# A pre-norm block-attention and mixture-of-experts layer on one core: score rows padded to 128, the down product in two banks, a new order

## The chip, the cores and the metric

The kernel runs on one core of one Trainium2 chip. The metric is the time of one execution on the device, in microseconds. Lower is better.

## The reference

Eight sequences of 256 tokens and 256 features go through attention and then through a mixture of experts. Each part has a layer norm ahead of it and a residual around it.

```python
x = L0_attn_hidden_states                                   # (8, 256, 256) float32
x = x + attn(layernorm(x), Wq, Wk, Wv, Wo)
x = x + ffn(layernorm(x), router_gate, expert_gate_up, expert_down)

def attn(...):        # 16 heads of 16, blocks of 32 keys
    scores = einsum('bhsd,bhjkd->bhsjk', q, kb) * 0.25
    scores = where(diag_mask, -inf, scores)                 # later keys of the query's own block
    w = softmax(scores, axis=-1) * include                  # one softmax per key block; blocks up to the own one
    out = einsum('bhsjk,bhjkd->bhsd', w, vb) / (sum(w) + 1e-6)
    return merge(out) @ Wo.T

def ffn(...):         # 8 experts, the best 2 for each token, inner size 128
    probs = softmax(hs @ router_gate.T)
    scores, ids = top_k(probs, 2); scores = scores / sum(scores)
    h = up * silu(gate)                                     # gate, up = x @ expert_gate_up[e]
    out = sum over the 2 experts of score * (h @ expert_down[e])
```

## The kernel before, in words

The eight sequences, numbered 0 to 7, are staged one behind the other, and several of them are in work at once. All work is cut into units with a name, a sequence and an index: `gu2.3` is unit 3 of stage `gu` of sequence 2. Five strings (`SP_ORDER`, `ACT_ORDER`, `POOL_ORDER`, `DVE_ORDER`, `PE_ORDER`) list by hand in which order each engine takes its units. Each engine walks its own string and waits on semaphores where a unit needs something, so a unit that waits holds back all that is behind it on its engine. `BANKS` says which of the eight PSUM banks each TensorE unit uses; `deal()` reads it, and `wait_until_free` makes a unit wait until the bank's user before it has been drained.

A product in float32r is made of three products, high by high, low by high and high by low (`three_products`, line 762). The stages of one sequence on TensorE are:

- `xT` transposes the normed input; `q`, `k`, `v` are the projections (float32r).
- `A` makes raw scores in bfloat16 (lines 835 to 838) for the row maxima, `am` on VectorE takes the maxima (line 654), `ms` on GpSimd splits them, `mT` transposes them. SyncE stores them to memory and loads them back (`mS`).
- `stack` on SyncE loads the split q and k of a sequence from memory into `QS` and `KS`, in nine DMAs (line 393). There are two such pairs of tiles, so `stack5` waits until all `B` units of sequence 3 have been done, and `A5.0` waits until all of `stack5` has landed.
- `B` makes the scores with the maximum subtracted (lines 867 to 870), `ex` on ScalarE takes the exponent, `PV` multiplies with v in float32 (line 882), `o` on VectorE divides and sums.
- `oT` and `wo` are the output projection, `res` on VectorE adds the residual, `x2T` transposes the second norm's result, `rt` makes the router's logits, `tr` and `tp` on VectorE and `top` on GpSimd make the scores of the experts, as three bfloat16 parts.
- `sT` transposes the scores (line 910) to 24 rows, eight experts by three parts. `sS` on ScalarE copies them to `st_sb`, which has 24 partitions. `sb` multiplies `st_sb` with the selection table `sel`, also 24 partitions, so that each expert's score lies on all partitions (line 918: two products per unit, four units per sequence).
- `gu` are the gate and up products of an expert, `th`, `gd`, `hp`, `hs`, `hl` on ScalarE, VectorE and GpSimd make the hidden values from them, `dn` is the down product: eight units, one per expert, summed in PSUM. `dx` on VectorE adds the residual and SyncE stores the result.

The two halves of the tokens (`t`) of the down product share one bank before. Its first unit begins with a product of one row and 512 columns that writes zeros to the whole bank (line 938), and all products after it add to them:

```python
if k == 0:
    pe.matmul(bank[:, :], sel[0:1, 1, :], sel[0:1, 2:6, :].rearrange("r e n -> r (e n)"),
              start=True, stop=False)
```

Of the kernel before, what the change touches and what calls it, by code (L numbers as in the profile page):

```python
# [28 lines left out]
P = 128  # L29
NB = 8  # L30
S = 256
# [42 lines left out]
    sS0 vS3 ex2.0 th0.0-1 bS0.0-1 w0.10 th0.2 oS1 th0.3 hs0.0-1 th0.4 bS0.2 hs0.2 w0.11 hs0.3 th0.5 bS0.3 w0.12
    th0.6 xS4 hs0.4 th0.7 qS4 ex2.1 hs0.5-6 kS4 x2S1 w0.13 ex2.2 hs0.7 ex2.3-5 mS3 top1 ex2.6-7 sS1 bS1.0
    th1.0-1 hs1.0-1 vS4 oS2 th1.2 w0.14 th1.3 bS1.1-2 th1.4 hs1.2-4 th1.5 ex3.0 bS1.3 th1.6 xS5 ex3.1 th1.7 qS5
    hs1.5-6 kS5 x2S2 ex3.2 hs1.7 ex3.3-5 mS4 top2 ex3.6-7 sS2 bS2.0 th2.0-1 hs2.0-1 vS5 oS3 th2.2 bS2.1 th2.3
    bS2.2 th2.4 hs2.2-3 th2.5 hs2.4 ex4.0 bS2.3 th2.6 xS6 hs2.5 ex4.1 th2.7 hs2.6 qS6 kS6 hs2.7 x2S3 ex4.2-5 mS5
    top3 ex4.6-7 sS3 bS3.0 th3.0-1 hs3.0-1 vS6 oS4 th3.2 bS3.1 th3.3 bS3.2 th3.4 hs3.2-3 th3.5 hs3.4 ex5.0 bS3.3
    th3.6 xS7 hs3.5 ex5.1 th3.7 hs3.6 qS7 hs3.7 kS7 x2S4 ex5.2-5 mS6 top4 ex5.6-7 sS4 bS4.0 th4.0-1 hs4.0-1  # L80
    bS4.1 th4.2-3 oS5 hs4.2 bS4.2 th4.4 hs4.3 th4.5 hs4.4 ex6.0 bS4.3 th4.6 hs4.5 ex6.1 th4.7 x2S5 hs4.6 ex6.2
    hs4.7 ex6.3-5 mS7 top5 ex6.6 sS5 ex6.7 bS5.0 th5.0-1 hs5.0-1 bS5.1 th5.2-3 oS6 hs5.2 bS5.2 th5.4 hs5.3 vS7
    hs5.4 th5.5 ex7.0 bS5.3 th5.6 hs5.5 ex7.1 th5.7 x2S6 hs5.6 ex7.2 hs5.7 ex7.3-5 top6 ex7.6 sS6 ex7.7 bS6.0
# [8 lines left out]
    hl2.0 hp2.1 hl2.1 hp2.2-3 hl2.2-3 hp2.4 res3 hl2.4 hp2.5 hl2.5 hp2.6 hl2.6 hp2.7 qP6 hl2.7 kP6 ms5 top3
    hp3.0 hl3.0 hp3.1 hl3.1 hp3.2-3 hl3.2-3 hp3.4 res4 hl3.4 hp3.5 hl3.5 hp3.6-7 hl3.6-7 qP7 kP7 ms6 top4 hp4.0
    hl4.0 hp4.1 hl4.1 hp4.2 hl4.2 hp4.3 hl4.3 hp4.4 res5 hl4.4 hp4.5 hl4.5 hp4.6 hl4.6 hp4.7 hl4.7 ms7 top5
    hp5.0 hl5.0 hp5.1 hl5.1 hp5.2 hl5.2 hp5.3 hl5.3 hp5.4 hl5.4 res6 hp5.5 hl5.5 hp5.6 hl5.6 hp5.7 hl5.7 top6
    hp6.0 hl6.0 hp6.1 hl6.1 hp6.2 hl6.2 hp6.3 hl6.3 hp6.4 res7 hl6.4 hp6.5-6 hl6.5-6 hp6.7 hl6.7 top7 hp7.0
# [911 lines left out]
```

## Time and profile before

| | us |
|---|---|
| median of 3 runs | 432.23 |
| lowest and highest of the 3 | 428.66, 438.18 |
| the profiled execution | 430.11 |
| its span, first to last instruction | 428.3 |

| engine | busy us | share of the span |
|---|---|---|
| TensorE, matmul | 399.1 | 93% |
| TensorE, weight load | 375.9 | 88% |
| VectorE | 319.5 | 75% |
| ScalarE | 182.6 | 43% |
| GpSimd | 173.6 | 41% |

The profiled execution lies 1.8 us above its span: that is the time around the first and the last instruction. Times in the rows are counted from the start of the span. Matmuls are pipelined: one matmul is shown for longer than it holds up the next, so the cost of one is read from the distance between two starts.

### The profile page before, as it was taken

The numbers are of one execution on the slowest core, as the hardware profiler recorded it, in microseconds if no ns is written. First come the engines' busy times: TensorE is split into PE (matmuls) and PEld (weight loads), VectorE is DVE, ScalarE is ACT, GpSimd is POOL, SyncE is SP. The second block draws the span as 40 slices with busy tenths as digits, with TensorE's granted clock in tenths as the row PEclk, the third lists the DMA queues.
The fourth block names the chain that finished last, engine by engine and source line by source line (L and its number), as shares of the span: only waits on it lengthen the run. The fifth ranks groups of instructions, "written<-read, shape, count | busy, mean of one in ns | idle before, by whom it ended". The sixth has DMA issues, their size and how long they took to land.

```text
span 428.3 us, 10156 instructions
## 1 busy us (share of the span) xinstructions
PE 399.1 (93%) x3650; PEld 375.9 (88%) x3650; DVE 319.5 (75%) x882; ACT 182.6 (43%) x406; POOL 173.6 (41%) x318
## 2 busy tenths in 40 slices
...
GB/s 178 114 205 233 160 84 117 167 63 148 85 68 98 119 93 52 63 67 155 27 27 75 108 103 27 43 52 162 37 20 20 21 24 27 3 26 0 26 2 24
DMA packets 30120, 33.41 MB, mean 78 GB/s; under 512 B 2744, under 2 KB 24888, under 8 KB 29904
## 3 DMA queue, kind: packets, MB, share of 16 engines
...
## 4 chain that ended last, share of the span: by engine, by line
PE 79%; DVE 6%; DMA 6%; POOL 3%; SPq 3%; issue 2%; ACT 0%; DVEq 0%; POOLq 0%
PE bank L762 39%; PE bank L882 17%; DMA KS<-parts_d 3%; PE bank L867 3%; PE bank L835 3%; DMA x_sb<-x 3%; DVE nmax L654 3%; SPq L393 2%; PE bank L918 2%; PE bank L799 2%; PE bank L870 2%; PE bank L869 1%; PE bank L868 1%; PE bank L838 1%; PE bank L836 1%
## 5 line engine op out<-in xcount | busy, mean ns | idle before, releaser
L882 PE MATMUL bank<-VB,PT 128*128 128x68 f32 x768 | 94.0, 274 | 0.0
L882 PEld LDWEIGHTS bank<-VB,PT 128*128 128x128 f32 x768 | 90.2, 192 | 0.1
L468 ACT ACTIVATE PT<-bank 128x384 f32<-128x384 f32 x128 | 55.5, 489 | 78.2 <-PE bank L870 45.9
L586 POOL TENSOR_TENSOR hid<-gsil,ups 128x256 f32<-128x256 f32 x64 | 48.1, 755 | 98.9 <-DVE ups L746 95.1
L762 PE MATMUL bank<-x_h,wgu_h 128*128 128x256 f32 x256 | 76.0, 297 | 0.0
L762 PE MATMUL bank<-x_l,wgu_h 128*128 128x256 f32 x256 | 71.9, 281 | 0.0
L762 PE MATMUL bank<-x_h,wgu_l 128*128 128x256 f32 x256 | 71.8, 280 | 0.0
L654 DVE TENSOR_REDUCE nmax<-bank 128x12 f32<-128x384 f32 x128 | 63.0, 550 | 7.3 <-PE bank L838 7.3
L744 DVE SCALAR_TENSOR_TENSOR gsil<-th,bank 128x256 f32<-128x256 f32 x64 | 26.7, 418 | 40.6 <-ACT th L491 38.9
L592 POOL TENSOR_TENSOR hid_l<-hid,hid_h 128x256 fp32r<-128x256 f32 x64 | 46.7, 736 | 24.0 <-ACT hid_h L495 24.0
L665 DVE TENSOR_TENSOR oblk<-bank,linv 128x192 f32<-128x192 f32 x128 | 54.2, 502 | 2.2
L762 PEld LDWEIGHTS bank<-x_h,wgu_h 128*128 128x128 f32 x256 | 48.1, 188 | 6.8 <-issue 6.8
L762 PEld LDWEIGHTS bank<-x_h,wgu_l 128*128 128x128 f32 x256 | 48.3, 189 | 0.0
L762 PEld LDWEIGHTS bank<-x_l,wgu_h 128*128 128x128 f32 x256 | 48.2, 188 | 0.0
L491 ACT ACTIVATE th<-bank 128x256 f32<-128x256 f32 x64 | 24.6, 384 | 48.8 <-PE bank L762 44.8
L835 PE MATMUL bank<-KS,QS 96*128 96x256 bf16 x128 | 36.4, 285 | 6.4 <-issue 3.3
L672 DVE TENSOR_REDUCE o_sb<-oblk 128x32 f32<-128x128 f32 (+1 forms) x128 | 39.2, 348 | 2.2
L762 PE MATMUL bank<-wdn_h,hid_h 128*128 128x256 f32 x128 | 37.9, 296 | 0.0
L762 PE MATMUL bank<-wdn_h,hid_l 128*128 128x256 f32 x128 | 36.0, 282 | 0.0
L762 PE MATMUL bank<-wdn_l,hid_h 128*128 128x256 f32 x128 | 36.0, 281 | 0.0
L495 ACT CAST hid_h<-hid 128x256 fp32r<-128x256 f32 x64 | 25.5, 406 | 23.4 <-POOL hid L586 22.8
L867 PE MATMUL bank<-QS,KS 120*128 120x256 bf16 x128 | 35.1, 274 | 0.0
...
## 6 DMA issues: line engine op xcount, KB each, us to landing
...
```

The costliest lines, as they stand in the source:

```text
L468: nc.scalar.activation(PT[k % 2][:, h % 2, :], bank_of("B", b, h)[:, 0:SC], ACT.Exp, scale=SCALE)\
L495: nc.scalar.copy(hid_h[:, k, :], hid[k % 2][:, :]).then_inc(hid_hi, 1)
L586: nc.gpsimd.tensor_tensor(hid[k % 2][:, :], gsil[k % 2][:, :], ups[k % 2][:, :], ALU.mult)\
L592: nc.gpsimd.tensor_tensor(hid_l[:, k, :], hid[k % 2][:, :], hid_h[:, k, :].bitcast(F32), ALU.subtract).then_inc(hid_lo, 1)
L654: nc.vector.tensor_reduce(nmax[:, 0:NC_, h], bank_of("A", b, h)[:, 0:SC] .rearrange("p (c s) -> p c s", s=BS), AX.X, ALU.max, negate=True)\
L665: last = nc.vector.tensor_tensor(oblk[:, h, :, :].rearrange("p d c -> p c d"), po[:, h, :, 0:HD], linv[:, h, :].unsqueeze(2).to_broadcast( ...
L672: nc.vector.tensor_reduce(o_sb[:, t, 2 * HD * k:2 * HD * (k + 1)].rearrange("p (h d) -> p h d", h=2), oblk[:, :, :, c], AX.X, ALU.add).the ...
L744: nc.vector.scalar_tensor_tensor(out=gsil[k % 2][:, :], in0=th[k % 2][:, :], scalar=1.0, in1=bank[:, 0:S], op0=ALU.add, op1=ALU.mult).then ...
L762: ins = pe.matmul(dst, lhs(a, k), rhs(c, k), start=first and n == 0, stop=last and n == len(todo) - 1)
L835: pe.matmul(bank[:, 0:S], q[0:DOT_ROWS, h, P:S], key[0:DOT_ROWS, h, :], start=True, stop=False)
L867: pe.matmul(bank[:, 0:S], key[:, h, 0:P], q[:, h, :], start=True, stop=False)
L882: last = pe.matmul(o[:, dst:dst + PW], PT[k % 2][:, n, src:src + P], v[:, t, 2 * k + n, :], start=True, stop=True)
```

## The change

- `sel` and `st_sb` have 128 partitions. GpSimd clears both at its start, before all else. The load of `sel` fills its first 24 partitions after the clearing, and so does the copy `sS`. The products of `sb` then run over 128 rows, 104 of which are zero.
- The two halves of the down product have a bank each. The first product of a half starts its bank, and the product of zeros is gone. `dx` reads the two banks.
- All five orders and `BANKS` are new. The same units stand in each order.

The string of TensorE is shown whole; of SyncE's the lines that hold most `stack` units. The strings of ScalarE, GpSimd and VectorE and `BANKS` are left out.

```diff
 SP_ORDER = """
...
-    qP2 kP2 xload4 stack2 mS1 w0.7 qP3 kP3 xres1 mS2 xload5 stack3 w0.8-10 xres2 w0.11 xload6 qP4 kP4 mS3 stack4
-    w0.12 dx0.0-1 xres3 xload7 qP5 kP5 mS4 stack5 dx1.0-1 xres4 qP6 kP6 mS5 stack6 dx2.0-1 xres5 qP7 kP7 mS6
...
+    qP2 xload4 kP2 stack2 mS1 w0.7-8 xload5 qP3 xres1 kP3 stack3 mS2 qP4 xres2 w0.9-10 kP4 w0.11-12 stack4 mS3
+    xload6 dx0.0-1 xload7 qP5 xres3 kP5 stack5 mS4 dx1.0-1 qP6 xres4 kP6 stack6 mS5 dx2.0-1 qP7 xres5 kP7 stack7
...
 PE_ORDER = """
-    xT0 k0.0 q0.0 k0.1 q0.1 v0 xT1 q1 k1 v1 xT2 A0.0-7 q2 mh0.0-1 k2 B0.0-2 PV0.0-1 mh0.2 B0.3 PV0.2 mh0.3
-    B0.4-5 A1.0 PV0.3 A1.1-5 PV0.4 A1.6-7 PV0.5 B0.6-7 xT3 PV0.6-7 mT1 v2 q3 k3 oT0 A2.0-2 wo0 A2.3-7 B1.0-2
-    PV1.0-1 B1.3 mT2 PV1.2 x2T0 B1.4-5 PV1.3 rt0 B1.6-7 PV1.4-7 v3 sT0 B2.0 sb0.0 gu0.0-1 sb0.1 gu0.2-3 oT1
-    sb0.2 gu0.4 wo1 gu0.5 A3.0 sb0.3 gu0.6 A3.1 xT4 A3.2 gu0.7 q4 B2.1 k4 A3.3 x2T1 PV2.0 A3.4 B2.2 A3.5 PV2.1
-    B2.3 A3.6-7 PV2.2 B2.4-5 rt1 PV2.3 mT3 B2.6 PV2.4 B2.7 dn0.0-1 PV2.5 sT1 PV2.6 dn0.2-3 sb1.0 gu1.0-1 dn0.4-5
-    PV2.7 v4 sb1.1 gu1.2 oT2 gu1.3 sb1.2 gu1.4 dn0.6-7 wo2 gu1.5 A4.0 B3.0 sb1.3 gu1.6 A4.1 xT5 A4.2 B3.1 gu1.7
-    q5 k5 A4.3 x2T2 PV3.0 A4.4 B3.2 A4.5 PV3.1 B3.3 A4.6-7 PV3.2 B3.4-5 rt2 PV3.3 mT4 B3.6 PV3.4 B3.7 dn1.0-2
-    PV3.5 sT2 dn1.3-5 sb2.0 gu2.0-1 dn1.6 PV3.6 dn1.7 PV3.7 v5 sb2.1 gu2.2 oT3 gu2.3 sb2.2 gu2.4 wo3 gu2.5 A5.0
-    B4.0 sb2.3 gu2.6 A5.1 xT6 A5.2 B4.1 gu2.7 q6 k6 A5.3 x2T3 PV4.0 A5.4 B4.2 A5.5 PV4.1 B4.3 A5.6-7 PV4.2
-    B4.4-5 rt3 PV4.3 mT5 B4.6 PV4.4 B4.7 dn2.0-2 PV4.5 sT3 dn2.3-5 sb3.0 gu3.0-1 dn2.6 PV4.6 dn2.7 PV4.7 v6
-    sb3.1 gu3.2 oT4 gu3.3 sb3.2 gu3.4 wo4 gu3.5 A6.0 B5.0 sb3.3 gu3.6 A6.1 xT7 A6.2 B5.1 gu3.7 q7 k7 A6.3 x2T4
-    PV5.0 A6.4 B5.2 A6.5 PV5.1 B5.3 A6.6-7 PV5.2 B5.4-5 rt4 PV5.3 mT6 B5.6 PV5.4 B5.7 dn3.0-2 PV5.5 sT4 dn3.3-5
-    sb4.0 gu4.0-1 dn3.6-7 PV5.6-7 sb4.1 gu4.2-3 oT5 sb4.2 gu4.4 wo5 gu4.5 A7.0 B6.0 sb4.3 gu4.6 A7.1-2 B6.1
-    gu4.7 A7.3 x2T5 PV6.0 A7.4 B6.2 A7.5 PV6.1 B6.3 A7.6-7 PV6.2 B6.4 rt5 PV6.3 B6.5 mT7 PV6.4 B6.6 dn4.0-2
-    PV6.5 sT5 dn4.3 B6.7 dn4.4-5 sb5.0 gu5.0-1 dn4.6-7 PV6.6-7 sb5.1 gu5.2-3 oT6 sb5.2 gu5.4 v7 wo6 gu5.5 B7.0
-    sb5.3 gu5.6 B7.1 gu5.7 x2T6 PV7.0 B7.2 PV7.1 B7.3 PV7.2 B7.4 rt6 PV7.3 B7.5 PV7.4 B7.6 dn5.0-2 PV7.5 sT6
-    dn5.3 B7.7 dn5.4-5 sb6.0 gu6.0-1 dn5.6-7 PV7.6-7 sb6.1 gu6.2-3 oT7 sb6.2 gu6.4 wo7 gu6.5 sb6.3 gu6.6-7 x2T7
-    dn6.0-1 rt7 dn6.2-7 sT7 sb7.0 gu7.0-1 sb7.1 gu7.2-3 sb7.2 gu7.4-5 sb7.3 gu7.6 dn7.0-1 gu7.7 dn7.2-7
+    xT0 q0.0 k0.0 q0.1 k0.1 v0 xT1 q1 k1 v1 xT2 A0.0-7 q2 mh0.0-1 k2 B0.0-1 mh0.2 B0.2 PV0.0-1 B0.3 mh0.3 PV0.2
+    B0.4 PV0.3 B0.5 A1.0-3 PV0.4 A1.4 PV0.5 A1.5-6 xT3 A1.7 B0.6-7 PV0.6-7 mT1 v2 oT0 q3 wo0 A2.0-2 k3 A2.3-4
+    xT4 A2.5 B1.0 x2T0 A2.6 B1.1 PV1.0 A2.7 B1.2 PV1.1 B1.3 PV1.2 rt0 B1.4 PV1.3 B1.5-6 PV1.4 B1.7 PV1.5-7 sT0
+    mT2 v3 sb0.0 gu0.0-1 sb0.1 gu0.2 oT1 A3.0-2 q4 gu0.3 A3.3 sb0.2 wo1 A3.4 gu0.4 A3.5 B2.0 gu0.5 sb0.3 k4 A3.6
+    B2.1 PV2.0 A3.7 gu0.6 B2.2 PV2.1 gu0.7 x2T1 B2.3 PV2.2 rt1 B2.4 PV2.3 B2.5-6 PV2.4 B2.7 PV2.5-6 dn0.0 sT1
+    dn0.1 PV2.7 dn0.2 mT3 sb1.0 gu1.0 v4 dn0.3 gu1.1 xT5 dn0.4 A4.0 dn0.5 sb1.1 gu1.2 A4.1 dn0.6 oT2 A4.2 dn0.7
+    q5 gu1.3 A4.3 sb1.2 wo2 A4.4 gu1.4 A4.5 B3.0 gu1.5 sb1.3 k5 A4.6 B3.1 PV3.0 A4.7 gu1.6 B3.2 PV3.1 gu1.7 x2T2
+    B3.3 PV3.2 rt2 B3.4 PV3.3 B3.5-6 PV3.4 B3.7 PV3.5-6 dn1.0 sT2 dn1.1 PV3.7 dn1.2 mT4 sb2.0 gu2.0 v5 dn1.3
+    gu2.1 xT6 dn1.4 A5.0 dn1.5 sb2.1 gu2.2 A5.1 dn1.6 oT3 A5.2 dn1.7 q6 gu2.3 A5.3 sb2.2 wo3 A5.4 gu2.4 A5.5
+    B4.0 gu2.5 sb2.3 k6 A5.6 B4.1 PV4.0 A5.7 gu2.6 B4.2 PV4.1 gu2.7 x2T3 B4.3 PV4.2 rt3 B4.4 PV4.3 B4.5-6 PV4.4
+    B4.7 PV4.5-6 dn2.0 sT3 dn2.1 PV4.7 dn2.2 mT5 sb3.0 gu3.0 v6 dn2.3 gu3.1 xT7 dn2.4 A6.0 dn2.5 sb3.1 gu3.2
+    A6.1 dn2.6 oT4 A6.2 dn2.7 q7 gu3.3 A6.3 sb3.2 wo4 A6.4 gu3.4 A6.5 B5.0 gu3.5 sb3.3 k7 A6.6 B5.1 PV5.0 A6.7
+    gu3.6 B5.2 PV5.1 gu3.7 x2T4 B5.3 PV5.2 rt4 B5.4 PV5.3 B5.5-7 PV5.4-5 dn3.0 PV5.6 sT4 dn3.1-2 mT6 sb4.0 gu4.0
+    PV5.7 dn3.3 gu4.1 dn3.4 A7.0 dn3.5 sb4.1 gu4.2 A7.1 dn3.6 oT5 A7.2 dn3.7 gu4.3 A7.3 sb4.2 wo5 A7.4 gu4.4
+    A7.5 B6.0 gu4.5 sb4.3 A7.6 B6.1 PV6.0 A7.7 gu4.6 B6.2 PV6.1 gu4.7 x2T5 B6.3 PV6.2 rt5 B6.4 PV6.3 B6.5 PV6.4
+    B6.6 PV6.5 dn4.0 B6.7 PV6.6 sT5 dn4.1-2 mT7 sb5.0 gu5.0 PV6.7 dn4.3 gu5.1 dn4.4-5 sb5.1 gu5.2 dn4.6 oT6
+    dn4.7 gu5.3 v7 sb5.2 wo6 gu5.4 B7.0 gu5.5 sb5.3 B7.1 PV7.0 gu5.6 B7.2 PV7.1 gu5.7 x2T6 B7.3 PV7.2 rt6 B7.4
+    PV7.3 B7.5 PV7.4 B7.6 PV7.5 dn5.0 B7.7 PV7.6 sT6 dn5.1-2 sb6.0 gu6.0 PV7.7 dn5.3 gu6.1 dn5.4-5 sb6.1 gu6.2
+    dn5.6 oT7 dn5.7 gu6.3 sb6.2 gu6.4 wo7 gu6.5 sb6.3 gu6.6-7 x2T7 dn6.0-2 rt7 dn6.3-7 sT7 sb7.0 gu7.0-1 sb7.1
+    gu7.2-3 sb7.2 gu7.4-5 sb7.3 gu7.6 dn7.0-1 gu7.7 dn7.2-7
 """
...
-        for n in (2 * k, 2 * k + 1) if stage in ("A", "B") else (k,):
+        for n in (0, 1) if stage == "dn" else (2 * k, 2 * k + 1) if stage in ("A", "B") else (k,):
...
-        sel = sb("sel", [MAX_ROWS, NE, P], BF16)
+        sel = sb("sel", [P, NE, P], BF16)
...
-        st_sb = sb("st_sb", [MAX_ROWS, S], BF16)
+        st_sb = sb("st_sb", [P, S], BF16)
...
-            sp.dma_start(sel[:, :, :].rearrange("p e n -> p (e n)"), selc.bitcast(BF16)).then_inc(sel_loaded, 16)
+            sp.wait_ge(rows_cleared, 1)
+            sp.dma_start(sel[0:MAX_ROWS, :, :].rearrange("p e n -> p (e n)"), selc.bitcast(BF16)).then_inc(sel_loaded, 16)
...
-                    nc.scalar.copy(st_sb[:, :], bank[0:MAX_ROWS, 0:S]).then_inc(drained["sT"], 1)
+                    if b == 0:
+                        act.wait_ge(rows_cleared, 2)
+                    nc.scalar.copy(st_sb[0:MAX_ROWS, :], bank[0:MAX_ROWS, 0:S]).then_inc(drained["sT"], 1)
...
         def _(pool):
+            nc.gpsimd.memset(sel[:, :, :], 0.0).then_inc(rows_cleared, 1)
+            nc.gpsimd.memset(st_sb[:, :], 0.0).then_inc(rows_cleared, 1)
             nc.gpsimd.memset(minus_half[:, :], -0.5).then_inc(half_set, 1)
...
-                    bank = bank_of("dn", b)
+                    bank = bank_of("dn", b, k)
...
-                    nc.vector.tensor_tensor(x1[b % 2][:, k, :], bank[:, H * k:H * (k + 1)], x1[b % 2][:, k, :], ALU.add)\
+                    nc.vector.tensor_tensor(x1[b % 2][:, k, :], bank[:, 0:H], x1[b % 2][:, k, :], ALU.add)\
...
-                    pe.wait_ge(drained["dn"], at(b, TT, TT))
+                    pe.wait_ge(drained["dn"], at(b, TT, k + 1))
...
                 if stage == "dn":
-                    if b == 0 and k == 0:
-                        pe.wait_ge(sel_loaded, 16)
...
                     if k == 0:
-
-                        pe.matmul(bank[:, :], sel[0:1, 1, :], sel[0:1, 2:6, :].rearrange("r e n -> r (e n)"),
-                                  start=True, stop=False)
+                        for t in range(TT):
+                            wait_until_free("dn", b, t)
                     pe.wait_ge(hid_lo, at(b, NE, k + 1))
                     for t in range(TT):
-                        last = three_products(bank[:, H * t:H * (t + 1)],
+                        last = three_products(bank_of("dn", b, t)[:, 0:H],
                                               lambda a, e: (hid_h, hid_l)[a][:, e, P * t:P * (t + 1)],
-                                              lambda a, e: (wdn_h, wdn_l)[a][:, e, :], (k,), False,
-                                              k == NE - 1 and t == TT - 1)
+                                              lambda a, e: (wdn_h, wdn_l)[a][:, e, :], (k,), k == 0, k == NE - 1)
```

## Rows read from the trace of the kernel before

**Rows 1.** Stretches: one sequence's period; engines' busy time, instructions, granted clock, DMA share, GB/s.

```profile
225.25:273.44 48.19, 48.19 (x455) 45.74 (x455) 36.63 (x103) 21.07 (x48) 19.86 (x35) 1.00 0.36 70
```

**Rows 2.** Groups by line and form, of `sb`: rows by columns, count, busy us, mean ns.

```profile
L918 PE MATMUL bank<-st_sb,sel 24*128 24x256 bf16 x64 | 12.4, 272 | 0.5 <-ACT st_sb L478 0.5
```

**Rows 3.** TensorE's matmuls in order of time around one `sb` unit: start us, duration us.

```profile
245.10 0.28 PE L762 MATMUL bank<-wdn_h,hid_l 128*128 128x256 f32 x1
245.31 0.39 PE L918 MATMUL bank<-st_sb,sel 24*128 24x256 bf16 x2
245.63 0.39 PE L762 MATMUL bank<-x_h,wgu_h 128*128 128x256 f32 x1
245.85 0.28 PE L762 MATMUL bank<-x_l,wgu_h 128*128 128x256 f32 x1
```

**Rows 4.** The same view around one product of zeros.

```profile
238.65 0.22 PE L870 MATMUL bank<-tables_b 128*128 128x128 bf16 x1
238.80 0.39 PE L938 MATMUL bank<-sel 1*128 1x512 bf16 x1
239.12 0.39 PE L762 MATMUL bank<-wdn_h,hid_h 128*128 128x256 f32 x1
239.34 0.28 PE L762 MATMUL bank<-wdn_l,hid_h 128*128 128x256 f32 x1
```

**Rows 5.** TensorE's weight loads in order of time, the last inside a `B` unit.

```profile
219.62 0.10 PEld L870 LDWEIGHTS bank<-tables_b 128*128 128x128 bf16 x1
```

**Rows 6.** TensorE's matmuls in order of time: into and out of float32r units.

```profile
219.67 0.22 PE L870 MATMUL bank<-tables_b 128*128 128x128 bf16 x1
...
219.90 0.28 PE L762 MATMUL bank<-x_l,wgu_h 128*128 128x256 f32 x1
...
153.28 1.45 PE L882 MATMUL bank<-VB,PT 128*128 128x68 f32 x12
...
154.74 0.29 PE L762 MATMUL bank<-wqkv_l,xt_h 128*128 128x256 f32 x1
```

**Rows 7.** The same view: starts of successive units `gu`, `dn`, `PV`, then `PV`, `B`.

```profile
247.15 0.28 PE L762 MATMUL bank<-x_h,wgu_h 128*128 128x256 f32 x1
...
248.56 0.28 PE L762 MATMUL bank<-wdn_h,hid_h 128*128 128x256 f32 x1
...
228.09 1.50 PE L882 MATMUL bank<-VB,PT 128*128 128x68 f32 x12
229.44 0.27 PE L867 MATMUL bank<-QS,KS 120*128 120x256 bf16 x1
```

**Rows 8.** Chain of work that ended last, around `stack2`: start us, us, what.

```profile
66.45 0.07 PE bank L870
66.59 0.32 SPq L393
...
70.26 9.40 DMA KS<-parts_d
79.70 0.28 PE bank L835
```

**Rows 9.** SyncE's DMA issues in order of time: first and last of `stack4`.

```profile
143.07 0.32 SPq L393 DMA_DIRECT2D QS<-parts_d  x1
...
146.71 0.42 SPq L393 DMA_DIRECT2D KS<-parts_d  x1
```

**Rows 10.** Line 393 at the end of `stack4`: its last DMA landed after the longest.

```profile
DMA to landing us min/median/max: 10.4/10.9/11.3
```

**Rows 11.** GpSimd in order of time at the start: start us, duration us, idle before.

```profile
0.96 1.91 POOL L508 MEMSET VB<- 128x2176 f32 x1
...
4.62 0.22 POOL L522 TENSOR_SCALAR veps<-mv 128x2 f32<-128x2 f32 x1 [0.55 <-DVE mv L609]
```

**Rows 12.** VectorE in order of time at the start: the second weight split, idle before.

```profile
10.44 0.96 DVE L600 TENSOR_TENSOR wqkv_l<-raw,wqkv_h 128x768 fp32r<-128x768 f32 x1 [2.22 <-ACT wqkv_h L411]
```

**Rows 13.** TensorE near the end, at `sT7`, with the idle time before it.

```profile
404.74 0.27 PE L910 MATMUL bank<-tables_b,spart 128*24 128x128 bf16 x2 [0.56 <-POOL spart L578]
```

More of the change, by code:

```diff
@@ L65 @@
 SP_ORDER = """
-    xres0 xload1 w0.0-2 xload2 w0.3 qP0.0 kP0.0 qP0.1 kP0.1 w0.4 stack0.0 xload3 stack0.1 qP1 kP1 w0.5-6 stack1
-    qP2 kP2 xload4 stack2 mS1 w0.7 qP3 kP3 xres1 mS2 xload5 stack3 w0.8-10 xres2 w0.11 xload6 qP4 kP4 mS3 stack4
-    w0.12 dx0.0-1 xres3 xload7 qP5 kP5 mS4 stack5 dx1.0-1 xres4 qP6 kP6 mS5 stack6 dx2.0-1 xres5 qP7 kP7 mS6
-    stack7 dx3.0-1 xres6 mS7 dx4.0-1 xres7 dx5.0-1 dx6.0-1 dx7.0-1
+    xres0 xload1 w0.0-2 xload2 w0.3 qP0.0 kP0.0 qP0.1 kP0.1 w0.4 stack0.0 stack0.1 qP1 kP1 xload3 w0.5-6 stack1
@@ L74 @@
[L74 to L83, printed above, removed]
@@ new lines @@
+    hs0.4-5 ex2.1 w0.11 th0.6 ex2.2 w0.12 th0.7 x2S1 ex2.3 hs0.6-7 w0.13 ex2.4-5 w0.14 top1 ex2.6-7 sS1 mS3
+    bS1.0 th1.0 vS4 hs1.0 xS5 th1.1 bS1.1 th1.2 hs1.1 oS2 hs1.2 qS5 th1.3 bS1.2 hs1.3 th1.4 ex3.0 th1.5 bS1.3
+    kS5 hs1.4-5 ex3.1 th1.6 ex3.2 th1.7 x2S2 ex3.3 hs1.6-7 ex3.4-5 top2 ex3.6-7 sS2 mS4 bS2.0 th2.0 vS5 hs2.0
+    xS6 th2.1 bS2.1 th2.2 hs2.1 oS3 hs2.2 qS6 th2.3 bS2.2 hs2.3 th2.4 ex4.0 th2.5 bS2.3 kS6 hs2.4-5 ex4.1 th2.6
+    ex4.2 th2.7 x2S3 ex4.3 hs2.6-7 ex4.4-5 top3 ex4.6-7 sS3 mS5 bS3.0 th3.0 vS6 hs3.0 xS7 th3.1 bS3.1 th3.2
```

67 lines of the change are left out of this document (36 added, 31 removed), and 12 rows, old and new, of the table BANKS.

## The prediction

> **What bounds the kernel now.** The first view to read is the table of stretches, cut at one sequence's period, because an average over the whole span mixes the start, the steady part and the end. From 225.25 to 273.44 us TensorE is busy for 48.19 of 48.19 us at the full clock, VectorE for 36.63, ScalarE for 21.07, GpSimd for 19.86, and the DMA engines for 0.36 of the time [rows 1]. So TensorE's string sets the pace there, and what one sequence costs on it is what one sequence costs. The second view is TensorE in order of time. The reader is to look at distances between starts, not at durations: a float32r product holds the next one up by 0.12 us (two of `gu` below), a `PV` unit of twelve takes 1.35, a `gu` unit of twelve 1.41, and a `dn` unit of six half of that, 0.71 [rows 7]. In that view a change of kind shows as a longer distance. The third view is the chain of work around 66 to 80 us, where TensorE does wait: `A2.0` starts at 79.70, when the last DMA of `stack2` has landed [rows 8].
>
> **What is removed.** There are 64 products in `sb` [rows 2], in 32 units. Around one unit the distances are 0.21, 0.32 and 0.22 us [rows 3], where the same products without a change of kind would take 0.12, 0.24 (two of 256 columns) and 0.12. The excess is 0.09 + 0.08 + 0.10 = 0.27 us, and 32 x 0.27 = 8.6 us. That it hangs on the 24 rows follows from a neighbour: a `B` unit's products have 120 rows, and the step from `PV` into one shows no excess, 1.35 us for twelve products of 0.11 [rows 7].
>
> The product of zeros has one row. It comes 0.15 us after a product of 128 columns that takes 0.06, it holds the next up by 0.32, and the product after that comes 0.22 later instead of 0.12 [rows 4]: 0.09 + 0.32 + 0.10 = 0.51 us, eight times, 4.1 us. Both sums lie on the engine that sets the pace, so together 12.7 us of path go. `sT` keeps its 24 columns and so its excess.
>
> **What is added on TensorE.** Two things in the new string cost time that the trace of before does price. The first: a float32r product that comes behind a short bfloat16 product starts its own kind late. From the last product of a `B` unit to the second of the `gu` unit behind it are 0.23 us [rows 6], where 0.06 + 0.12 would do: 0.05 us for each such entry. A `PV` unit between two float32r units costs nothing in sum, 153.28 to 154.74 being 1.46 for twelve products and one [rows 6], so what the way out costs the way in has given back. I counted both strings by neighbours, `sb` left aside. Before, 19 units of float32r stand behind a unit of `A`, `B`, `mT`, `mh` or `PV`, and 21 `PV` units stand behind float32r or a transpose, which cancel. After, they are 53 and 7, since `dn`, `gu` and `A` now alternate. The change is 46 x 0.05 = 2.3 us. Its ends are 0 and 2.7 (53 x 0.05).
>
> The second: once padded, `sb` is a bfloat16 product in front of a float32r unit in 30 of 32 places. Its last product has 256 columns, not 128, so the entry behind it costs 0.05 us or less. I take 0.05, the only row of such an entry, hence 1.5 us; the other end is 0.
>
> So TensorE's own work falls by 12.7 - 2.3 - 1.5 = 8.9 us.
>
> The padded products load weights over all 128 rows instead of 24. In the trace a load over 128 rows of bfloat16 starts at 219.62 and takes 0.10 us [rows 5], and the product that uses it starts at 219.67 [rows 6]: such loads lie beside other products, so I take 0. The Trainium skill has a rule that speaks against this: "TensorE: Matmul & The Clock Gate", Part 3, says that a weight load overlaps with running matmuls only where the row groups differ, and a padded table shares all of them with its neighbours. By that rule each of 64 loads would lie bare; the row decides against it, and the rule is kept as a rival below.
>
> **What the new order does to waits.** `stack(b)` may start when `B(b-2).7` is done, and `A(b).0` needs all of it. In the trace the last product of `B0.7` ends at 66.52, SyncE issues from 66.59 on, and `A2.0` starts at 79.70: 13.2 us [rows 8]. So I add up what TensorE has to do between the two in the new string.
> - Sequences 4, 5 and 6: three `PV` (4.05), five `dn` (3.55), two `gu` (2.82), `v` (1.41), `xT` (0.44, four transposes of 0.11), `sT` (0.40 with its excess), `mT` (six of 0.06, 0.35), `sb` (0.24), and 0.1 for entries: 13.3. Of that 0.17 go, since the next unit starts that much before the last product is done. 13.1 us of cover against 13.2: a wait of 0.1 each. Before, the cover was 22 us.
> - Sequence 3: three `PV`, three `gu` (4.23), `v`, two `sb`, `sT`, `mT`, `oT`, 0.1 for entries: 11.3. A wait of 1.9.
> - Sequence 7: four `PV` (5.40), five `dn`, two `gu`, `sT`, `mT`, `sb`, entries: 12.7. A wait of 0.5.
> - Sequence 2 waits as before. `xT3` (0.44) moves ahead of `B0.7`, out of the cover; against that `xload3`, one issue of about 0.4 us on SyncE, no longer stands between the two halves of `stack0`. I put both at 0 together, with ends of half a microsecond.
>
> In sum 2.7 us of new waits, all on the path, as all of TensorE's string is queued behind `A(b).0`. The price of a stack is the loosest number: `stack4` took 146.71 + 11.3 - 143.07 = 14.9 us [rows 9, 10]. I take 13.2 because that is the one row where `A` waited, and in the new order, as there, the maxima's store is issued behind the stack and not ahead of it.
>
> The Trainium skill, "DMA: Bandwidth & Descriptors", gives about 27 GiB/s per DMA engine in its opening table; 1.5 MB over 16 engines would then take 3.4 us, as an estimate, and the new waits would be gone, as in the first rival. The row of 13.2 us disagrees and decides.
>
> The end: behind `rt7` stand five `dn` units in the new string, six and none of the zeros in the old, and `sT7` already had 0.56 us of idle time there for the scores [rows 13]. One `dn` less of cover is 0.7 us more wait.
>
> **What is put at nothing or little.** The two memsets: 2176 float32 per partition took 1.91 us [rows 11]. `sel` has 1024 bfloat16, so 0.45 us by bytes to 0.9 by elements, `st_sb` a quarter of it: 0.6 to 1.1 us on GpSimd, ahead of the first layer norm, which sat idle for 0.55 [rows 11]. At most 0.6 us of delay is left, and VectorE has 2.22 us of idle time before the second weight split, behind which the first sequence's next step stands [rows 12]. If that cover were gone, 0.6. SyncE's wait for the clearing holds back all later loads, but the clearing is done by about 2 us and the load comes at about 4.5. ScalarE's wait for `st_sb` is met a hundred microseconds earlier.
>
> The down product holds two banks from `dn.0` to `dx`, some 13 us of the new string, instead of one. At `dn.0` TensorE waits for both. VectorE drains most banks and has 48.2 - 36.6 = 11.6 us of idle time per sequence [rows 1], of which about 10 remain at a shorter period. Bank waits I put at 0.5 us in all; the trace of before shows none in this stretch, so the ends are 0 and, at one `PV` drain of about a `PV` unit's length per steady sequence, 4 x 1.3 = 5.
>
> **The sum.** 430.1 - 8.9 + 2.7 + 0.7 + 0.5 = 425.1 us, made against the profiled execution; 425 is my forecast, 1.2% less. The median of the three runs is 2.1 us above the profiled one, because one of them is 438.18; in the same difference it would be 427.
>
> **The rivals.**
> - *The stacks land in time.* Nothing but the sequence 3 wait speaks for a stop; if a stack takes 11 us in the new order, with no other load in its way, all five waits go, and with them the bank waits: 430.1 - 8.9 + 0.7 = 421.9, and 420 if the entry behind `sb` costs nothing too. Against it: no stack in the trace was as short as that.
> - *The stacks become the bound (slower).* Place: TensorE at `A(b).0`. The waits are five times the landing time less the covers, 5n - 63.3 us. At n = 14.2 they eat the whole saving; at 14.9, the row of `stack4`, they are 11.2 and the time is 433.6. Over 2% slower it is from n = 16 on. For it speaks that 14.9 was seen; against it, that other loads were beside it.
> - *The weight load of the padded product lies bare.* 64 x 0.10 = 6.4 us: 431.5. Rows 5 and 6 speak against it.
> - *The padding does not do what it says*, and the excess around `sb` has another cause than its rows. Then 8.6 us stay and the 1.5 are not added; the longer string hides about 1 us of the waits: 431. The one-row product with the same excess on both sides [rows 4] speaks against it.
>
> **How the numbers follow.** The forecast has 0.50, the stacks in time 0.27, the stacks as the bound 0.15, the bare load and the failing padding 0.04 each. The range goes from 418 (no waits, no entry costs) to 432, which leaves out the upper part of the slower cases and holds some 0.85. Two per cent is about what a measurement of this kernel can tell from no change, since its runs spread over 2.2%. Faster by more than that means 421.5 or less on the profiled scale: most of the first rival and the lower edge of the forecast, 0.29. Slower by more than 2%, 438.7, is the far end of the second rival, 0.07. Within lies 0.64.
>
> **What would show it.** In the trace after, the distances around `sb` should be 0.12 and no line 938 be left; `sT` keeps its 0.09 and 0.20. The period of a sequence should be near 47 us. `A3.0` should show idle time of about 2 us released by the DMA into `KS`, `A4.0` to `A6.0` next to none, `A7.0` about half a microsecond, `sT7` about 1.3. I am wrong if the idle time stands in front of `PV`, `dn` or `gu` units, so with banks, if a stack takes other than 13 us, or if the new neighbours cost nothing.

## The result, and the profile after

The changed kernel takes 417.67 us (median of four runs, 417.14 to 418.75), the kernel before beside it 430.63 (428.66 to 438.18). The ratio is 0.972, with a 95% interval of 0.966 to 0.978: faster by 2.2 to 3.4%. It leaves out the slow run of the kernel before, of 438.18 us, and so is not the quotient of the two medians. The forecast was 425 us with a range from 418 to 432, so the time lies just below the range. The profiled execution took 417.23 us with a span of 415.4.

The span is 12.9 us shorter. It falls into two parts at `A2.0`, the first scores of sequence 2, where TensorE waits for `stack2` in both kernels. Up to there it is 75.41 us instead of 79.70 [rows 8], 4.3 less. From there to the start of the last matmul it is 336.75 instead of 345.33, 8.6 less. The forecast had 0 and 5.0.

The steady part first: the stretch table over one period, from `A5.0` to `A6.0` (columns as in [rows 1]).

```profile
198.67:245.69 47.02, 47.02 (x452) 45.83 (x453) 36.48 (x103) 21.04 (x49) 19.20 (x35) 1.00 0.36 71
```

A period is 47.02 us instead of 48.19 [rows 1], and TensorE still fills all of it. Next the group of `sb` by line and form, and TensorE in order of time at `A5.0` and around the `sb` unit that follows it (start, duration, engine, line, operation, tiles).

```profile
L924 PE MATMUL bank<-st_sb,sel 128*128 128x256 bf16 x64 | 12.4, 276 | 0.5 <-ACT st_sb L483 0.5
```

```profile
198.32 0.27 PE L769 MATMUL bank<-wdn_h,hid_l 128*128 128x256 f32 x1
198.67 0.28 PE L841 MATMUL bank<-KS,QS 96*128 96x256 bf16 x1
...
199.19 0.22 PE L844 MATMUL bank<-tables_b 128*128 128x128 bf16 x1
199.22 0.36 PE L769 MATMUL bank<-wdn_h,hid_h 128*128 128x256 f32 x1
199.42 0.28 PE L769 MATMUL bank<-wdn_l,hid_h 128*128 128x256 f32 x1
...
199.90 0.28 PE L769 MATMUL bank<-wdn_h,hid_l 128*128 128x256 f32 x1
200.02 0.39 PE L924 MATMUL bank<-st_sb,sel 128*128 128x256 bf16 x2
200.17 0.36 PE L769 MATMUL bank<-x_h,wgu_h 128*128 128x256 f32 x1
200.37 0.28 PE L769 MATMUL bank<-x_l,wgu_h 128*128 128x256 f32 x1
```

The group is a trap: its busy time is the same 12.4 us as in [rows 2], since a matmul's recorded duration says nothing of the gaps. The distances do. From the last product ahead of `sb` to the second behind it were 0.75 us [rows 3]; now they are 200.37 - 199.90 = 0.47, which is 0.12 + 0.24 + 0.12 and no more. So the excess of 0.28 is gone, and the float32r unit behind `sb` starts without the 0.05 us that the prediction put there. Behind a product of 128 columns that entry is still paid: from 199.19 to 199.42 are 0.23 us, as in [rows 6].

Where TensorE waits now (the bracket is the idle time and what ended it):

```profile
82.70 0.52 PE L805 MATMUL bank<-cst,xn 128*128 128x128 f32 x3 [1.17 <-DVE xn L621]
108.72 0.28 PE L841 MATMUL bank<-KS,QS 96*128 96x256 bf16 x1 [1.33 <-DMA KS<-parts_d]
393.38 0.27 PE L916 MATMUL bank<-tables_b,spart 128*24 128x128 bf16 x2 [0.74 <-POOL spart L585]
```

These are `x2T0`, `A3.0` and `sT7` [rows 13]. `A5.0` and `A7.0` wait too, but too briefly to show as idle time: `A5.0` starts 0.35 us behind the last `dn` product (198.32 to 198.67, above) where 0.12 is usual, and 0.05 us after the last DMA of `stack5` has landed; `A7.0` does the same. `A4.0` and `A6.0` do not wait, and no `dn`, `gu` or `PV` unit waits for a bank.

I took the distance of every pair of neighbouring units from `A2.0` on, less what the units take without a change of kind. The excess over both strings, by kind:

| from `A2.0` on, us | forecast | measured |
|---|---|---|
| gaps around `sb` | -8.6 | -9.0 |
| entry behind the padded `sb` | +1.5 | 0 |
| products of zeros | -4.1 | -4.1 |
| entries of float32r behind `A`, `B`, `mT`, `PV` | +2.3 | +2.4 |
| waits for stacks | +2.7 | +1.9 (`A3.0` 1.5, `A5.0` and `A7.0` 0.2 each) |
| wait at `sT7` | +0.7 | +0.2 |
| waits for banks | +0.5 | 0 |
| `x2T0`'s wait for VectorE | not named | +1.3 |
| waits at `mT2`, `mT3`, `mT4` that are gone | not named | -1.3 |
| sum | -5.0 | -8.6 |

The start, in VectorE and GpSimd in order of time:

```profile
8.58 0.96 DVE L607 TENSOR_TENSOR wqkv_l<-raw,wqkv_h 128x768 fp32r<-128x768 f32 x1 [0.61 <-ACT wqkv_h L414]
```

```profile
0.72 0.95 POOL L504 MEMSET sel<- 128x1024 bf16 x1 [0.29 <-POOLq L1002]
1.60 0.31 POOL L505 MEMSET st_sb<- 128x256 bf16 x1
...
5.30 0.22 POOL L529 TENSOR_SCALAR veps<-mv 128x2 f32<-128x2 f32 x1
```

The two clearings take 1.26 us, a little above the bound of 1.1, and the layer norm's `veps` starts 0.68 us later than in [rows 11]. That cost is hidden, as forecast: VectorE's second weight split starts at 8.58 us and not at 10.44 [rows 12], because the second load of the first weights landed earlier in this execution (7.69 instead of 9.55 us). Why the rest of the start is shorter is a question for the experiments.

### The profile page after: what moved, and what is told of

Its sections match the earlier page's. It is cut to its first block, busy times and chain, and to the rows that moved or that the text cites. A ratio compares the mean times of both kernels' runs of the same rounds, so it can differ in the third digit from the quotient of the medians.

```text
span 415.4 us, 10151 instructions
## 1 busy us (share of the span) xinstructions
PE 388.2 (93%) x3642; PEld 375.7 (90%) x3642; DVE 316.8 (76%) x882; ACT 184.2 (44%) x406; POOL 174.7 (42%) x320
## 3 DMA queue, kind: packets, MB, share of 16 engines
q1 hardware_dynamic: 30072, 32.78, 36.5%
## 4 chain that ended last, share of the span: by engine, by line
PE 72%; DVE 10%; DMA 8%; issue 3%; POOL 3%; SPq 3%; DVEq 0%; ACT 0%; POOLq 0%
PE bank L769 37%; PE bank L888 15%; DMA KS<-parts_d 6%; DVE nmax L661 4%; PE bank L873 3%; SPq L396 3%; PE bank L841 3%; PE bank L805 2%; DMA x_sb<-x 2%; DVE oblk L672 2%; PE bank L907 2%; PE bank L924 2%; PE bank L876 2%; PE bank L874 2%; PE bank L875 2%
## 5 line engine op out<-in xcount | busy, mean ns | idle before, releaser
L769 PE MATMUL bank<-wdn_h,hid_h 128*128 128x256 f32 x128 | 39.3, 307 | 0.0
```

The lines of the kernel that those rows point to most:

```text
L769: ins = pe.matmul(dst, lhs(a, k), rhs(c, k), start=first and n == 0, stop=last and n == len(todo) - 1)
```

## Experiments

Times are medians, with the lowest and highest in brackets; "against" gives the kernel before, run beside it on the same chip. The diffs are excerpts.

**1. The padding alone** (old order, one bank, the product of zeros kept).

```diff
 kernel before
-        sel = sb("sel", [MAX_ROWS, NE, P], BF16)
+        sel = sb("sel", [P, NE, P], BF16)
...
-        st_sb = sb("st_sb", [MAX_ROWS, S], BF16)
+        st_sb = sb("st_sb", [P, S], BF16)
...
+            nc.gpsimd.memset(sel[:, :, :], 0.0).then_inc(rows_cleared, 1)
+            nc.gpsimd.memset(st_sb[:, :], 0.0).then_inc(rows_cleared, 1)
```

> The kernel before with the padding alone: old order, product of zeros kept. Theory A (the excess around sb hangs on the 24 rows and goes whole, 0.28 us x 32 = 9.0; the weights landed 1.9 us earlier in the changed kernel because the memsets delay the second load of x from 6.45 to 7.1 us): 430.6 - 9.0 - 1.9 = 419.7. Rival B (the earlier landing at the start is chance of one run): 421.6. Rival C (the new order made the gain, the padding little): 427 or more.

421.16 us (420.25 to 422.66) against 431.05, ratio 0.978 (0.971 to 0.985). The gaps around `sb` fall by 9.0 us. The string from `A2.0` on is 339.39 us, 5.9 shorter than before and not 9.0, since in this profile the granted clock was 0.50 from 76.9 to 80.3 us and `wo1` and `x2T7` waited for VectorE. The padding alone carries most of the gain.

**2. The rest without the padding's effect**: all of the change, but `sb` over 24 rows.

```diff
 changed kernel
-                        last = pe.matmul(bank[:, S * n:S * (n + 1)], sel[:, 2 * k + n, :], st_sb[:, :],
+                        last = pe.matmul(bank[:, S * n:S * (n + 1)], sel[0:24, 2 * k + n, :], st_sb[0:24, :],
```

> The changed kernel with its sb products over 24 rows again; tiles, memsets, order and banks as changed. Theory A: 9.0 us come back, and a longer string hides the waits at A3.0 (1.5) and A5.0 (0.3): 417.7 + 9.0 - 1.8 = 424.9. Rival C: 419 or less.

426.29 us (423.97 to 429.62) against 431.05. From `A2.0` on it takes 345.98 us, 9.2 more than the changed kernel and 0.6 more than before: without the padding the new order and the two banks win nothing there, because the new entries and waits use up what the zeros give. The expectation that a longer string hides the waits did not come true: `A3.0` and `A7.0` stood idle for 1.2 us each.

**3. How many rows are enough**: the same line with 64 and with 96 rows.

> The changed kernel, with the products that spread the scores (sb) made over 64 of the 128 cleared rows. Theory A (it is any product over fewer rows than the whole array that pays, since the 120-row products around it pay nothing and the 24-row ones do): the whole 8 to 9 us comes back, 426 us, with about 0.1 us of gap ahead of each sb pair and 0.2 behind it. Rival B (the price goes with the count of idle rows, so at 64 of 128 about half of what 24 rows cost): about 422. Rival C (only the quarter of the array that a product of 32 rows or fewer fits in pays): 417.7.

> The changed kernel, with the score products over 96 of the 128 cleared rows: where the price of a product over fewer rows begins. Theory A (it is paid below the whole height only where the rows fit in a half, since 64 rows paid the whole and the 120-row products pay nothing): nothing is paid, 417 to 419, 0.06 us of gap ahead of sb and none behind. Rival B (the price goes by quarters of the height, so 96 rows pay as 64 do, and 120 rows count as four quarters): 426.

64 rows: 426.61 us (425.11 to 428.81) against 429.41; 345.81 us from `A2.0` on. 96 rows: 419.5 us in one run; 337.46. TensorE around the same `sb` unit, first over 64, then over 96 rows:

```profile
203.35 0.28 PE L769 MATMUL bank<-wdn_h,hid_l 128*128 128x256 f32 x1
203.56 0.39 PE L924 MATMUL bank<-st_sb,sel 64*128 64x256 bf16 x2
203.88 0.38 PE L769 MATMUL bank<-x_h,wgu_h 128*128 128x256 f32 x1
204.11 0.28 PE L769 MATMUL bank<-x_l,wgu_h 128*128 128x256 f32 x1
```

```profile
202.37 0.28 PE L769 MATMUL bank<-wdn_h,hid_l 128*128 128x256 f32 x1
202.50 0.39 PE L924 MATMUL bank<-st_sb,sel 96*128 96x256 bf16 x2
202.65 0.36 PE L769 MATMUL bank<-x_h,wgu_h 128*128 128x256 f32 x1
202.85 0.28 PE L769 MATMUL bank<-x_l,wgu_h 128*128 128x256 f32 x1
```

From first to last start it is 0.76 us over 64 rows, as over 24 [rows 3], and 0.48 over 96, as over 128. So of the heights tried 24 and 64 rows pay the whole price, 96 and 128 none: it does not go by the count of idle rows. The Trainium skill, "TensorEngine Tiling (Array Packing)", Key Properties, states: "Changing tiling mode (not just tile) drains the TensorE", and Tiling Modes lists modes of 32, 64 and 128 rows; the traces agree, at 0.28 us for a pair of `sb` products, if 96 and 120 rows count as 128.

**4. The product of zeros put back** into the first of the two banks.

```diff
 changed kernel
+                        pe.matmul(bank_of("dn", b, 0)[:, :], sel[0:1, 1, :], sel[0:1, 2:6, :].rearrange("r e n -> r (e n)"),
+                                  start=True, stop=False)
```

> The changed kernel with the product of zeros put back into the first of its two banks (one row of weights, 512 columns of zeros), eight times. Theory A (a product over one row between products over 128 costs what the trace of before shows for it, 8 x 0.51 = 4.1 us, whatever the order): the excess over nominal from A2.0 on grows by about 4 us and the time goes from 417.7 to about 421.8. Rival B (it costs only its own 512 columns, 0.22 each, as the other bank's products run on past it): about 419.5. Rival C (it is swallowed by the waits that stand behind it in the new order, A3.0 and A7.0 first of all): 418 to 418.5, with those two waits shorter by as much.

421.79 us (420.75 to 422.96), where the changed kernel took 418.22 beside it. From `A2.0` on the string is 340.31 us, 3.56 longer. Read by itself each product costs 0.51 to 0.52, as forecast; against the changed kernel it adds 0.46 to 0.50, 3.8 in sum, since `dn.0` paid an entry there already. Of that the waits swallow a little, in the way of rival C: `A5.0` and `A7.0` wait 0.45 us less together, `A3.0` as long as before. One of the products:

```profile
237.13 0.38 PE L945 MATMUL bank<-sel 1*128 1x512 bf16 x1
237.44 0.39 PE L769 MATMUL bank<-wdn_h,hid_h 128*128 128x256 f32 x1
237.67 0.28 PE L769 MATMUL bank<-wdn_l,hid_h 128*128 128x256 f32 x1
```

**5. The start.** Three kernels try the parts of the change that touch it: the clearing moved to VectorE, the third `x` load moved back in front of the second half of `stack0`, and the changed kernel once more as it is.

```diff
 e3_memsets_on_vector
-            nc.gpsimd.memset(sel[:, :, :], 0.0).then_inc(rows_cleared, 1)
+            nc.vector.memset(sel[:, :, :], 0.0).then_inc(rows_cleared, 1)
 e4_xload3_back
-    xres0 xload1 w0.0-2 xload2 w0.3 qP0.0 kP0.0 qP0.1 kP0.1 w0.4 stack0.0 stack0.1 qP1 kP1 xload3 w0.5-6 stack1
+    xres0 xload1 w0.0-2 xload2 w0.3 qP0.0 kP0.0 qP0.1 kP0.1 w0.4 stack0.0 xload3 stack0.1 qP1 kP1 w0.5-6 stack1
```

> The changed kernel with the two memsets on VectorE, which is idle at the start, so that the second load of x goes out at about 6.45 us as before. Theory A (that load ahead of the weights' landing costs 1.9 us at the first product): first product at about 12.1 us, 419.6. Rival B (chance): first product near 10.3 us or anywhere, no change beyond the spread of 0.8 us, 417.7.

> The changed kernel with xload3 put back between the two halves of stack0 on SyncE. Theory A: the second half goes out one issue, 0.46 us, later, A0.4 starts 0.5 to 1 us later, and the half-speed stretch of TensorE's clock may last longer there (up to 1.5 us): 418.2 to 420. Rival: the half is not what A2.0 hangs on, no change, 417.7.

> The changed kernel as it is, profiled a second time beside the other runs, for the spread of its start. Theory A (the 4.3 us by which A2.0 came earlier belong to the change's order of x loads and to the copies beside them): A2.0 at 75.0 to 76.0 again and the first product near 10.3. Theory B (they are the landing of the first weights and the length of the half-speed stretch of this one execution): A2.0 anywhere from 75.4 to 79.7, with the stretch from A2.0 to the end at 336.5 to 337.5 either way, and a time of 417 to 420.

> The kernel before, profiled a second time, for the spread of its start. If the 4.3 us by which A2.0 came earlier in the changed kernel are of the change, A2.0 stands at 79 to 80.5 again and the first product at 12.1; if they are the landing of the first weights and the number of half-speed stretches in one execution, A2.0 lies between 75.5 and 80 and the first product between 10 and 12. From A2.0 to the last matmul 345 to 346 either way, unless there are more half-speed stretches, at some 1.7 us each.

The clearing on VectorE: 419.7 us (417.58 to 423.13); the second `x` load was issued at 6.45 us as before, and the first product still came at 11.24, so that load's time does not set it alone. The third load back: 419.28 us (417.91 to 420.75), `A2.0` at 78.52. The changed kernel again: 418.22 us, `A2.0` at 77.19, and from there to the end 336.75, the same to 0.01 us (though `A3.0` waited 0.4 longer and `A5.0` and `A7.0` less). The kernel before again: 430.12 us, `A2.0` at 79.27, 345.77 from there. So the string from `A2.0` on repeats to half a microsecond, and the start does not: over all sixteen profiles of kernels with any part of the change `A2.0` lies between 74.6 and 78.6. In all nineteen profiles here the second load of the first weights is issued at 2.2 us and lands between 7.21 and 10.01, and the first product follows 2.6 to 2.9 us later.

**6. What spreads the times.** In 83 runs the kernel before took 424.91 to 438.78 us, 45 of them above 430, with a mean granted clock from 0.992 down to 0.957; the changed kernel took 417.14 to 419.01 in eight, with 0.983 or more. Three kernels with parts of the change, over more runs: everything but the padding and the clearing; the clearing alone (old order, `sb` over 24 rows); the padding alone a second time.

> The new order and the two banks without the product of zeros, with 24 rows and nothing cleared. By the sum for the part from A2.0 on (24-row gaps stay, zeros go, entries and waits come) it ends within 1 us of the kernel before. Theory A (the start is shorter by the new order): A2.0 at 75 to 77 and 424 to 426. Theory B (it is shorter by the clearing on GpSimd, which moves the table's and the second x load behind the first weights): A2.0 at 79 to 80 as before and 428 to 430. Theory C (spread alone): A2.0 anywhere, and the times spread as those of the kernel before do, 426 to 438.

> The kernel before with the tables cleared over 128 rows by GpSimd, and the score products still over 24 rows, in the old order. The part from A2.0 on is that of the kernel before (345 to 346). Theory A (order): A2.0 at 79 to 80, 429 to 431, the times spread up to 438. Theory B (clearing): A2.0 at 75 to 77, 425 to 427 and no times above 430. Theory C (spread alone): as the kernel before.

> The padding with the old order a second time, over more runs. The products from A2.0 on give 8.9 us less than the kernel before. Theory A (order): A2.0 at 79 to 80 and a median of 420 to 422, with times spread over 10 us as those of before. Theory B (clearing): A2.0 at 75 to 77, 418 to 420, spread of 3 us. Theory C (spread alone): 420 to 421 with some runs up to 429.

Order and banks alone: 425.54 us, all twelve runs between 424.32 and 427.82; `A2.0` at 75.37 and 344.57 from there. The clearing alone: 432.2, from 427.14 to 437.24, seven of twelve above 431, with `A2.0` at 76.74. The padding alone: 422.59, from 419.85 to 431.21, with `A2.0` at 75.89. Order and clearing thus each came with an early start without the other, in the profiles taken. The spread belongs to the old order, not to the clearing and not to the 24 rows. One profile of that order caught a long half-speed stretch. The stretch table of the padding alone (second time), then TensorE at `mT3`:

```profile
132.10:133.80 1.70, 1.70 (x21) 1.69 (x18) 1.63 (x6) 0.73 (x2) 1.33 (x4) 1.00 0.00 0
133.80:135.50 1.70, 1.19 (x12) 1.08 (x12) 1.60 (x9) 0.51 (x2) 1.40 (x4) 0.99 0.00 0
135.50:138.90 3.40, 3.40 (x23) 3.27 (x23) 3.13 (x14) 1.28 (x3) 0.00 (x0) 0.50 0.22 63
138.90:142.30 3.40, 3.40 (x18) 2.64 (x18) 3.30 (x10) 0.87 (x2) 0.83 (x4) 0.50 0.29 74
142.30:145.70 3.40, 3.40 (x18) 3.40 (x18) 0.80 (x3) 0.00 (x0) 0.00 (x0) 0.50 1.04 175
145.70:149.00 3.30, 3.30 (x29) 3.12 (x29) 2.55 (x7) 1.10 (x3) 0.00 (x0) 1.00 1.08 191
```

```profile
133.42 1.53 PE L887 MATMUL bank<-VB,PT 128*128 128x68 f32 x12
135.47 0.80 PE L850 MATMUL bank<-tables_b,mpart 128*128 128x128 bf16 x6 [0.51 <-POOL mpart L571]
```

The granted clock falls to 0.50 (1.2 of 2.4 GHz) at 135.5, just behind the wait for GpSimd ahead of `mT3`, and returns at 145.7, though TensorE is busy for all of those 10.2 us. Read from the starts, the wait is 0.67 us here (0.51 of it shown as idle time). Both profiles of the kernel before have it too, 0.68 and 0.69 us, without a fall of the clock there; in the first:

```profile
139.25 0.44 PE L845 MATMUL bank<-tables_b,mpart 128*128 128x128 bf16 x5 [0.51 <-POOL mpart L566]
```

**7. The old order without that wait**: `mT3` behind `B2.6` and `mT4` behind `B3.6`, in the kernel before and in the padding alone.

```diff
-    B2.3 A3.6-7 PV2.2 B2.4-5 rt1 PV2.3 mT3 B2.6 PV2.4 B2.7 dn0.0-1 PV2.5 sT1 PV2.6 dn0.2-3 sb1.0 gu1.0-1 dn0.4-5
+    B2.3 A3.6-7 PV2.2 B2.4-5 rt1 PV2.3 B2.6 mT3 PV2.4 B2.7 dn0.0-1 PV2.5 sT1 PV2.6 dn0.2-3 sb1.0 gu1.0-1 dn0.4-5
```

> The kernel before with mT3 moved behind B2.6 and mT4 behind B3.6, so that TensorE works for 0.57 us where it waited 0.71 and 0.28 us for GpSimd. Theory A (this wait sets off the half-speed stretches of 10 us that make the long times): no time above 430 and no mean clock below 0.975 in twelve runs, median 426 to 428. Theory B (the stretches come from elsewhere in the old order): the times go on spreading from 426 to 437 with two in five above 431, as for the kernel before.

> The old order with the padding and mT3 and mT4 moved in the same way. Theory A: 418.5 to 421 in every run, where the padding alone gave 419.9 to 431.2. Theory B: some runs above 424.

Unpadded: 427.43 us, all twelve runs between 424.52 and 429.58, beside seventeen of the kernel before from 424.91 to 436.86, eleven of them above 430. Padded: 419.58, from 418.82 to 422.0. In the trace of the unpadded one `mT3` follows `B2.6` at once:

```profile
138.75 0.22 PE L870 MATMUL bank<-tables_b 128*128 128x128 bf16 x1
138.91 0.49 PE L845 MATMUL bank<-tables_b,mpart 128*128 128x128 bf16 x6
```

Two moved units take the long times away, for 0.9 us of waiting removed; the runs below 430 hardly change (six of the kernel before have a median of 428.4). That the long times come with these two units where they stood is shown. That it is the wait there which lets the clock fall was seen once, in the trace above; no run above 430 was profiled, so for those it is argued.

**8. The same price at the transposes.** `sT` still has 24 columns; here its input is padded to 128, and all of its rows are copied.

```diff
 changed kernel
-        spart = sb("spart", [P, TT, NPART, NE], BF16)
+        spart_all = sb("spart", [P, TT, P], BF16)
...
-                        last = pe.transpose(bb[0:MAX_ROWS, P * t:P * (t + 1)],
+                        last = pe.transpose(bb[:, P * t:P * (t + 1)], spart_all[:, t, :], ident_b)
```

> The changed kernel, with the score parts padded from 24 to 128 columns (cleared once by GpSimd in place of the padded rows), so that the transposes of the scores (sT) make 128 rows and their copy fills all rows. Theory A (the transposes with 24 columns pay a switch of 0.09 us ahead of the four and 0.20 behind them, as the rows of the trace show, 0.29 x 8 = 2.3 us): 415.4 us, unless the wait of sT7 and sb7 on the vector engine stays the later, which takes 0.3 of it. Rival B (the switch is paid for rows of weights alone and not for their columns, the gap behind sT being the first product's own latency): 417.7. Rival C (the wider weight load and the longer store of 128 rows cost more than the switch): 418.5 or more.

416.78 us (415.1 to 418.89), 1.4 less than the changed kernel beside it (417.48 to 419.01). The two spreads overlap, so the traces decide. TensorE around `sT2`, first in the changed kernel, then padded:

```profile
188.41 0.28 PE L769 MATMUL bank<-wdn_h,hid_l 128*128 128x256 f32 x1
188.63 0.28 PE L916 MATMUL bank<-tables_b,spart 128*24 128x128 bf16 x2
188.84 0.38 PE L769 MATMUL bank<-wdn_h,hid_h 128*128 128x256 f32 x1
189.06 0.28 PE L769 MATMUL bank<-wdn_l,hid_h 128*128 128x256 f32 x1
```

```profile
190.78 0.28 PE L769 MATMUL bank<-wdn_h,hid_l 128*128 128x256 f32 x1
190.90 0.28 PE L916 MATMUL bank<-tables_b,spart 128*128 128x128 bf16 x2
190.99 0.37 PE L769 MATMUL bank<-wdn_h,hid_h 128*128 128x256 f32 x1
191.19 0.28 PE L769 MATMUL bank<-wdn_l,hid_h 128*128 128x256 f32 x1
```

0.65 us have become 0.41, 0.24 for each of eight places and not the 0.29 expected: few columns pay the price as few rows do. In its profile `A3.0` waited 2.16 us and the clock was at half from 110.7 to 114.1, which gave part of the gain back.

**9. A better version**: the padded `sT`, `q4` ahead of `A3.0` (with other banks for `A3.0` to `A3.5`, and VectorE's `oS1` ahead of `am3.0`), and `x2T0` behind `B1.1`; then the same with `x2T0` in its place.

```diff
-    xT4 A2.5 B1.0 x2T0 A2.6 B1.1 PV1.0 A2.7 ...
+    xT4 A2.5 B1.0 A2.6 B1.1 x2T0 PV1.0 A2.7 ...
-    ... oT1 A3.0-2 q4 gu0.3 A3.3
+    ... oT1 q4 A3.0-2 gu0.3 A3.3
```

> The changed kernel with the score parts padded to 128 columns as in sT_128_columns, and three steps moved in the order: q4 ahead of A3.0 (with the banks of A3.0 to A3.5 dealt anew and VectorE's oS1 ahead of am3.0), so that 1.4 us of products stand where A3.0 waited for stack3; and x2T0 behind A2.6 and B1.1, where it waited 1.3 us for VectorE. Theory A (both waits are gaps in front of one unit that other units fill): from A2.0 to the last matmul 334.4 (336.3 less the 1.9 of the half-speed stretch behind A3.0) less 1.4 less 1.1, about 332, and a time of 412.5 to 414. Rival B (the waits move: A3.0 waits as long behind q4, since stack3's issue hangs on the products of block 1 and comes no earlier, and A4.0 waits for stack4): 416 to 417.

> As better_order, with x2T0 left in its old place: 1.3 us more than better_order by theory A (414 to 415.3), the same as better_order by the rival that the waits only move.

414.95 us (413.92 to 415.26) against 429.15, ratio 0.967 (0.963 to 0.971), the fastest here; with `x2T0` left, 416.11 (415.06 to 417.81). Theory A missed. From `A2.0` on the string took 334.90 us, where it expected 332, and 334.52 with `x2T0` left, so moving `x2T0` gained nothing there; in the profiles the lower time comes from the start (`A2.0` at 74.56 and 77.55). The waits moved: `A3.0` still waits behind `q4`, `A5.0` and `A7.0` wait 0.5 and 0.4 us, and where `x2T0` waited, both heads of `A2.6` now do, the one for ScalarE, the other for VectorE:

```profile
81.27 0.28 PE L840 MATMUL bank<-KS,QS 96*128 96x256 bf16 x1 [0.59 <-ACT PT L471]
82.26 0.28 PE L840 MATMUL bank<-KS,QS 96*128 96x256 bf16 x1 [0.53 <-DVE nmax L660]
...
108.46 0.28 PE L840 MATMUL bank<-KS,QS 96*128 96x256 bf16 x1 [0.64 <-DMA KS<-parts_d]
```

## Why the prediction was wrong

The direction and the main terms held; the size did not: costs that the sum added were put too high, and the start was put at nothing. By its own steps:

- **The gaps around `sb`: right.** 8.6 forecast, 9.0 measured, and experiments 1 to 3 show that the rows are the cause. The two rivals that denied it (the bare weight load, the padding without effect) fall.
- **The product of zeros and the entries: right.** 4.1 and 2.3 forecast, 4.1 and 2.4 measured.
- **The entry behind the padded `sb`: wrong**, by 1.5 us. The prediction took 0.05 us from its only row of an entry, behind a product of 128 columns. Behind the 256 columns of `sb` nothing is left of it.
- **The waits: too large**, by about 1.8 us net (3.9 for stacks, `sT7` and banks, where 2.1 of waits came in all). The stacks took 12.1 to 13.3 us from first issue to last landing, not 13.2 throughout; of five sequences 3, 5 and 7 waited, and only `A3.0` for more than 0.2 us. No bank was ever waited for. `x2T0`'s 1.3 us were not named; the waits at `mT2` to `mT4` were not named either, and their 1.3 us went.
- **The start at 0: wrong**, by 4.3 us in the profiled execution. They lie mostly in when the first weights landed (first product at 12.14 before, 10.32 after) and in how long the clock stood at half speed around `A0` to `q2` (36.5 to 43.4 us before, 33.5 to 36.9 after). No part of the change could be shown to own them: `A2.0` moves by 1.8 us between the two profiles of the changed kernel and by 4 over all variants of it. The medians hold another term that the prediction lacks: 45 of 83 runs of the kernel before lie above 430 us, at a mean clock of 0.98 or less, and this goes when `mT3` and `mT4` are moved out of their wait (experiment 7). The new order happens to have moved them. Among runs with a mean clock of 0.984 or more the medians are 427.2 (20 of 83 runs) and 418.1 (7 of 8), 9.1 apart, where the string from `A2.0` on accounts for 8.6.

So of the 12.9 us between the profiled executions, 5.0 were forecast, 3.6 come from terms that were mis-sized, mostly costs put too high, and 4.3 from the start, for which no term stood in the sum. What remains open is why the start is late in both profiles of the kernel before, and in that of experiment 7 without the padding (`A2.0` at 79.41). These three are the only profiles without any part of the change, and all three are later than the other sixteen, so chance alone is a poor account of it.
